# Routing weights inside the routed-attention loop; self-attention and expert routing in one loop, with a gather list by one-hot products

**Profile.** How to read it: one execution, slowest core, us unless ns; L and a number is a source line. 1 busy time by engine, 2 the same in 40 slices (tenths; PEclk the granted TensorE clock), 3 DMA queues, 4 the chain that set the end, 5 groups by cost and what they waited for, 6 DMA issues and landing times. The chain is left out here.

```text
span 1957.1 us, 44492 instructions
## 1 busy us (share of the span) xinstructions
PE 1716.8 (88%) x17430; PEld 1281.7 (65%) x17430; DVE 1020.2 (52%) x2765; ACT 576.5 (29%) x1344; POOL 288.6 (15%) x335
## 2 busy tenths in 40 slices
PE   4999999589997659999999997999998540999997
PEld 2767676489996535555555543777776440999997
DVE  3666666356673445666666664666666630111111
ACT  2545555234442111000000002555554320111111
POOL 1010100146553000000000001101010005122212
PEclk9999999689998769999999998999999755999999
DMA  3101010600000010000000001110132043666662
GB/s 107 34 23 34 24 39 21 172 3 3 3 3 8 1 30 1 0 0 0 0 0 0 0 0 33 34 32 26 34 109 88 21 137 117 203 179 184 184 173 73
DMA packets 63074, 104.45 MB, mean 53 GB/s; under 512 B 7728, under 2 KB 40624, under 8 KB 62896
## 3 DMA queue, kind: packets, MB, share of 16 engines
q1 hardware_dynamic: 55744, 93.48, 15.2%
q0 software_dynamic: 7152, 8.43, 2.6%
HBM read 86.22 MB, written 16.59 MB: 53 GB/s over the span
## 5 line engine op out<-in xcount | busy, mean ns | idle before, releaser
L1252 PE MATMUL switch_m_ps<-switch_held_wqkv,switch_xnT 128*128 128x384 f32 x1024 | 358.8, 489 | 1.0 <-ACT switch_xnT L1292 1.0
L1252 PEld LDWEIGHTS switch_m_ps<-switch_held_wqkv,switch_xnT 128*128 128x128 f32 x1024 | 189.8, 191 | 139.8 <-issue 45.1
L1331 DVE SCALAR_TENSOR_TENSOR switch_qkv<-switch_m_ps,held_route,switch_qkv 128x384 f32<-128x384 f32 x240 | 148.1, 617 | 115.5 <-PE switch_m_ps L1252 114.8
L1793 PEld LDWEIGHTS moe_h_ps<-moe_xsT,moe_w 128*128 128x128 f32 x1248 | 146.5, 193 | 1.9
L385 PE MATMUL x_turn_ps<-res_ident,x_probs 128*128 128x128 f32 x1024 | 143.7, 276 | 4.1 <-DVE x_probsT L523 2.4
L1793 PE MATMUL moe_h_ps<-moe_xsT,moe_w 128*128 128x128 f32 x1248 | 146.6, 276 | 0.0
L1357 DVE SCALAR_TENSOR_TENSOR res_x<-switch_o_ps,held_route,res_x 128x256 f32 (+1 forms) x256 | 123.8, 484 | 34.8 <-PE switch_o_ps L1279 19.7
L1803 PE MATMUL moe_y_ps<-moe_held_w,moe_hiddenT 128*128 x624 | 141.0, 379 | 0.0
L385 PEld LDWEIGHTS x_turn_ps<-res_ident,x_probs 128*128 128x128 f32 x1024 | 118.7, 141 | 32.0 <-issue 19.5
L357 PE MATMUL x_stage_ps<-x_ctxT,x_weights_wk 128*128 128x512 f32 x256 | 130.5, 634 | 7.7 <-ACT x_queries L433 3.0
L1279 PE MATMUL switch_o_ps<-switch_held_wo,switch_headT 128*128 128x512 f32 x256 | 130.2, 602 | 0.6 <-ACT switch_headT L1312 0.4
(11 more groups left out here) (273 smaller groups left out, 2601.3 us busy)
## 6 DMA issues: line engine op xcount, KB each, us to landing
moe_w<-in_L_ffn_w SPq DMA_DIRECT2D x39, 1024.0 KB, 4.9
x_ctxT<-in_ctx_T SPq DMA_DIRECT2D x32, 512.0 KB, 3.9
moe_held_w<-in_L_ffn_w SPq DMA_DIRECT2D x1, 8192.0 KB, 29.0
rows<-gate_zeros SPq DMA_DIRECT2D x1, 5031.0 KB, 20.0
moe_xs<-rows SPq DMA_DIRECT2D x39, 129.0 KB, 2.1
res_x<-in_x SPq DMA_DIRECT2D x2, 1024.0 KB, 6.9
switch_held_wo<-in_L_ffn_o_proj SPq DMA_DIRECT2D x1, 2048.0 KB, 17.7
out<-res_x SPq DMA_DIRECT2D x1, 2048.0 KB, 24.8
```

The source lines that it names most:

```text
L1252: mm = nc.tensor.matmul(m_ps[e % M_BANKS][:, 0:3 * FFN_HEAD], xnT[p][:, k, :], wqkv[:, e, k, :], start=k == 0, stop=k == KC - 1)
L1331: ins = nc.vector.scalar_tensor_tensor(qkv[p][:, :], product, weight, qkv[p][:, :], ALU.mult, ALU.add)
L1793: mm = nc.tensor.matmul(h_ps[n][:, f * P:(f + 1) * P], w1[j % EXPERT_WEIGHTS][:, k, at:at + P], xsT[j % 2][:, k, :], start=k == 0, stop=k ...
```

**Starting point.**

- measured time, median of 3 (range): 1960.45 us (1959.63 to 1964.77)
- span of the profiled execution, granted TensorE clock: 1957.1 us, 0.930 of full speed
- its own time, busy PE / DVE / ACT / POOL: 1716.8 / 1020.2 / 576.5 / 288.6 us
- PE share of the span: 88%
- first expert product `moe_h_ps` (L1793), all 39 tiles: 146.6 us
- second expert product `moe_y_ps` (L1803), all 39 tiles: 141.0 us
- `moe_w` load, 39 of 1024 KB, us to landing: 4.9
- `rows<-gate_zeros`, 5031 KB, us to landing: 20.0

**Reference program.**

```python
# block 3: routed attention, E = 16 experts, head 128
logits = l2norm(flat, -1) @ l2norm(sim_matrix, 0) - sigmoid(gates)
gated  = relu(logits); mask = gated > 0            # rows with no active expert take their top 2
rw     = softmax(where(mask > 0, gated, -inf))     # the routing weights
q, k, v = einsum('btc,ech,bte->bth', x, {q,k,v}_proj, rw)
out    = einsum('bth,ehc,bte->btc', causal_attention(q, k, v), o_proj, rw)

# block 5: self-attention on the rows themselves
scores = softmax(einsum('bld,bmd->blm', x, x), axis=1)   # over l, the scores being symmetric
return einsum('blm,bmd->bld', scores, x)

# block 6: mixture of 8 experts, hidden 1024, top 2
gate_probs = softmax(einsum('bnd,de->bne', x, gate_w))
top_k_probs, top_k_idx = top_k(gate_probs, 2)            # weights: divided by their sum
h      = gelu(einsum('bnd,edf->benf', x, w1))
output = einsum('bne,bend->bnd', comb, einsum('benf,efd->bend', h, w2))
```

**Modification.** In block 3 the stage `switch_router` goes. Its loads start in the stage before; `switch_attention` computes the logits of a tile (step L) right behind its turning (steps n, X), six tiles ahead of the attention. The weights are worked out in five batches of 2, 4, 4, 4 and 2 tiles, 26 small DVE steps a batch: those of the first batch before the first projection, the others two behind each expert's projection. Reciprocal square roots move from ACT and DVE to a power on POOL. Loops over tiles are written out.

Blocks 5 and the router of 6 become `self_and_route`, a loop over 8 pairs of tiles with its own order on each engine: scores and sums are made in 64x64 halves without a mask, rows are divided by the sum on ACT, and each pair's normalised rows are stored to HBM, turned and multiplied by the gate in the same loop. The table of zeros, the scatter and the scans go. Places come from matmuls of the chosen experts with ones; the list of source rows, output rows and weights for each place of each tile comes from comparisons that make one-hot tables (`in_tile`, `in_place`) and 32 matmuls on them. `moe_experts` fetches each tile's rows by an indirect DMA on POOL, four tiles ahead, and there are 40 tiles instead of 39.

```diff
 def load_switch(sp, res, a):
 
+    sp.dma_start(res.sim[:], a["L0_ffn_sim_matrix"].rearrange("(k p) e -> p k e", p=P)).then_inc(res.switch_loaded, 16)
...
-def switch_router(nc, res, a):
-
...
-                dve_step(nc.vector.tensor_tensor(res.route[:], score[:], wide(best), ALU.mult))
-
-
-
-
-
 SWITCH_ORDER = ["M0", "n", "M1", "a", "M2", "M3", "b", "M4", "M5", "p", "M6", "M7", "c", "M8", "d", "M9", "o0", "M10",
-                "o1", "M11", "o2", "M12", "o3", "X", "M13", "o4", "M14", "o5", "M15", "o6", "o7"]
+                "o1", "M11", "o2", "M12", "o3", "X", "M13", "o4", "M14", "o5", "L", "M15", "o6", "o7"]
 M_BANKS, O_BANKS = 4, 2
 O_PER = 2
+PAIRS_OUT = EXPERTS // O_PER
+ROUTE_AHEAD = 6
+ROUTED = [(0, 2), (2, 6), (6, 10), (10, 14), (14, 16)]
+ROUTE_STEPS = 26
+
+
+def switch_steps():
+
+
+    for u in range(2):
+        yield from ((u, "n", 0), (u, "X", 0), (u, "L", 0))
+    for s in range(ROUTE_STEPS):
+        yield 0, "r", s
+    for e in range(EXPERTS):
+        yield 0, "M", e
+        if e < 4 * 3 and e % 3 == 0:
+            yield from ((2 + e // 3, "n", 0), (2 + e // 3, "X", 0))
+        elif e < 4 * 3 and e % 3 == 1:
+            yield 2 + e // 3, "L", 0
+    for t in range(TILES):
+        batch = [b for b, (first, last) in enumerate(ROUTED) if first == t + 2]
+        for what in SWITCH_ORDER:
+            if what[0] == "M":
+                if t + 1 < TILES:
+                    yield t + 1, "M", int(what[1:])
+                for b in batch:
+                    for s in (2 * int(what[1:]), 2 * int(what[1:]) + 1):
+                        if s < ROUTE_STEPS:
+                            yield b, "r", s
+            elif what in "nXL":
+                if t + ROUTE_AHEAD < TILES:
+                    yield t + ROUTE_AHEAD, what, 0
+            else:
+                yield t, what[0], int(what[1:] or 0)
...
+                settled(nc.gpsimd.memset(minus_half[:], -0.5), s_half, 1)
+                pool.wait_ge(res.switch_loaded, 16 * SWITCH_LOADS)
+                nc.gpsimd.tensor_tensor(sim_sq[:], sim[:], sim[:], ALU.mult).then_inc(s_simsq, 1)
+                pool.wait_ge(s_var, 1)
+                nc.gpsimd.tensor_tensor(res.rstd[:, :, 0], var_eps[:], minus_half[:], ALU.pow).then_inc(s_rstd, 1)
+                pool.wait_ge(s_rstd, 1)
+                settled(nc.gpsimd.tensor_tensor(row_norm[:], res.rstd[:, :, 0], res.rstd[:, :, 0], ALU.mult),
+                        s_row_norm, 1)
+                settled(nc.gpsimd.tensor_tensor(row_norm[:], row_norm[:], res.mean_var[:, :, 1], ALU.mult),
+                        s_row_norm, 2)
+                settled(nc.gpsimd.tensor_scalar(row_norm[:], row_norm[:], float(DIM), TINY, ALU.mult, ALU.add),
+                        s_row_norm, 3)
+                pool.wait_ge(s_simsum, 1)
+                settled(nc.gpsimd.tensor_tensor(sim_norm[:], sim_norm[:], minus_half[:, 0:EXPERTS], ALU.pow), s_sim, 1)
+                for k in range(KC):
+                    nc.gpsimd.tensor_tensor(sim[:, k, :], sim[:, k, :], sim_norm[:], ALU.mult).then_inc(s_sim, 1)
+                nc.gpsimd.tensor_tensor(row_norm[:], row_norm[:], minus_half[:], ALU.pow).then_inc(s_row_norm, 1)
 
...
+                def logit(u):
+                    pe.wait_ge(s_xnT, u + 1)
+                    pe.wait_ge(s_sim, KC + 1)
+                    for k in range(KC):
+                        mm = nc.tensor.matmul(b_ps[:, 0:EXPERTS], xnT[:, u, k, :], sim[:, k, :],
+                                              start=k == 0, stop=k == KC - 1)
+                    mm.then_inc(s_logit, 1)
+
+                def project(u, e):
                     if e == 0:
                         pe.wait_ge(s_xnT, u + 1)
-                    pe.wait_ge(s_added, EXPERTS * u + e + 1)
+                    after(pe, s_added, EXPERTS * u + e - M_BANKS + 1)
                     for k in range(KC):
-                        mm = nc.tensor.matmul(m_ps[e % M_BANKS][:, 0:3 * FFN_HEAD], xnT[p][:, k, :], wqkv[:, e, k, :],
+                        mm = nc.tensor.matmul(m_ps[e % M_BANKS][:, 0:3 * FFN_HEAD], xnT[:, u, k, :], wqkv[:, e, k, :],
                                               start=k == 0, stop=k == KC - 1)
                     mm.then_inc(s_m, 1)
 
...
+                def routes(b):
+
+
+                    first, last = ROUTED[b]
+                    shape = [P, last - first, EXPERTS]
...
+                    dve.wait_ge(s_dots, last)
+                    dve.wait_ge(s_row_norm, 4)
+                    dve_step(nc.vector.tensor_tensor(w_logits, dots[:, first:last, :], wide(row_norm[:, first:last]),
+                                                     ALU.mult))
+                    yield
+                    dve_step(nc.vector.tensor_tensor(w_logits, w_logits, gates[:].unsqueeze(1).to_broadcast(shape),
+                                                     ALU.subtract))
+                    yield
+                    source, ranks = w_logits, rank[:].unsqueeze(1).to_broadcast(shape)
+                    for chosen in (w_one, w_two):
+                        dve_step(nc.vector.tensor_reduce(w_peak, source, AX.X, ALU.max))
+                        yield
+                        dve_step(nc.vector.tensor_tensor(w_score, source, wide(w_peak), ALU.is_equal))
+                        yield
+                        dve_step(nc.vector.tensor_tensor(w_score, w_score, ranks, ALU.mult))
+                        yield
+                        dve_step(nc.vector.tensor_reduce(w_best, w_score, AX.X, ALU.max))
+                        yield
+                        dve_step(nc.vector.tensor_tensor(chosen, ranks, wide(w_best), ALU.is_equal))
+                        yield
+                        if chosen is w_one:
...
+                for t, what, n in switch_steps():
+                    if what == "n":
+                        after(dve, s_turn, t - 1)
+                        normalise(nc, res, xn[t % 2][:, :], t).then_inc(s_xn, 1)
+                    elif what == "r":
+                        if n == 0:
+                            routing_now = routes(t)
+                        next(routing_now)
+                    elif what == "M":
+                        project(t, n)
...
-def self_attention(nc, res, a):
+MOE, HIDDEN, CHOSEN = 8, 1024, 2
+FC = HIDDEN // P
+
+
+ROW_TILES = -(-((CHOSEN * TOKENS + MOE * (P - 1)) // P) // 2) * 2
+ROWS = ROW_TILES * P
+BELOW_ALL_LOGITS = 1.0e30
+ITEMS = CHOSEN * TILES
+ITEMS_AT_ONCE = 8
+
+
+SELF_ORDER = {
+    "tensor": "out.-2 turn.0 turns.-4 logit.-5 score.0".split(),
+    "scalar": "rows.4 copies.1 keep.0 exp.5 copy.6".split(),
+    "vector": "inv.5 stats.4 aggr.4 norm.7 peak.6 norms.3 add.5".split(),
+    "pool": "eps.-3 rstd.-3".split(),
+}
+
...
+def self_and_route(nc, res, a, rows, out):
+
 
...
                 sp.dma_start(before[:], a["before"]).then_inc(s_w, 16)
+                sp.dma_start(lower[:].rearrange("p a b -> p (a b)"), a["lower"].to_broadcast([P, MOE * MOE])).then_inc(s_w, 16)
                 sp.dma_start(tile_row[:], a["tile_row"].to_broadcast([P, ROW_TILES])).then_inc(s_w, 16)
+                sp.dma_start(places[:], a["places"].to_broadcast([P, P])).then_inc(s_w, 16)
                 sp.dma_start(token[:], a["token"]).then_inc(s_w, 16)
-                sp.wait_ge(s_zero, 2)
-
-                sp.dma_start(rows.rearrange("(t p) d -> p t d", p=P),
-                             zeros[:, :].unsqueeze(1).to_broadcast([P, ROW_TILES, ROW])).then_inc(s_zeroed, 16)
-                sp.dma_start(out.rearrange("(t p) d -> p t d", p=P), res.x[:]).then_inc(s_begun, 16)
-                sp.wait_ge(s_w, 80)
-                sp.wait_ge(s_zeroed, 16)
-                sp.wait_ge(s_begun, 16)
+                table, target = (m.rearrange("(t p) d -> p t d", p=P) for m in (rows, out))
+                for u in range(PAIRS_OF_TILES):
+                    sp.wait_ge(s_x, u + 1)
+                    sp.dma_start(pair_of(target, u), pair_of(res.x, u)).then_inc(s_begun, 16)
+                    sp.wait_ge(s_normed, u + 1)
+                    sp.dma_start(pair_of(table, u), pair_of(normed, u)).then_inc(s_rows, 16)
+                sp.wait_ge(s_begun, 16 * PAIRS_OF_TILES)
+                sp.wait_ge(s_rows, 16 * PAIRS_OF_TILES)
+
...
+                def step(what, u):
+                    these = slice(PAIR * u, PAIR * (u + 1))
+                    if what == "eps":
+                        pool.wait_ge(s_aggr, PAIR * (u + 1))
+                        nc.gpsimd.tensor_scalar(var_eps2[:, these], mean_var[:, these, 1], LN_EPS, None,
+                                                ALU.add).then_inc(s_var2, 1)
+                    elif what == "rstd":
+                        pool.wait_ge(s_var2, u + 1)
+                        nc.gpsimd.tensor_tensor(rstd2[:, these], var_eps2[:, these], minus_half[:, these],
+                                                ALU.pow).then_inc(s_rstd2, 1)
+
+                nc.gpsimd.memset(minus_half[:], -0.5).then_inc(s_half, 1)
```

(154 more changed lines are left out.)

741 lines of the change are left out of this document (276 added, 465 removed).

**Forecast.** The prediction took dependent steps and stage boundaries to set the time where TensorE is starved, and TensorE to bound the routed-attention loop and experts. Its sum was 1960 - 33 - 29 + 7 = 1905 us, range 1875 to 1935.

**Outcome.** The edit saved 3.9% of the run time.

The changed kernel takes 1887.57 us, median of 4 runs (1881.43 to 1887.80), against 1961.70 us (1959.63 to 1964.77) for the kernel before in the same session: ratio 0.9613, 95% interval 0.9589 to 0.9637. The profiled executions differ by 1957.1 - 1885.7 = 71.4 us.

The account below looks back on a forecast made before the run.

Parts of the forecast that it names:

- Block 3: Router work moved into the routed-attention loop: 40 us gained up to the first sum, minus 7 in the loop, net 33.
- the first weighted sum: Start of the routed-attention stage: first sum 20 us after the stage began, where it took 60; a gain of 40.
- the price inside the loop: Logit matmuls moved into the TensorE-limited routed-attention loop: about 0.5 us for each of 14 tiles, minus 7.
- VectorE has room for the other four batches of routing steps: Routed-attention loop: TensorE is the limit there, so VectorE can take these steps; only the logit matmuls were charged, 7 us.
- Self-attention and gate logits: Blocks 5 and 6: 43 + 34 = 77 us become one pipelined loop of 73 us.
- fill and drain: Start and end of the loop shared by self-attention and second router: 17 us.
- the pair: Loop shared by self-attention and second router: each of 8 pairs of tiles takes about 7 us.
- Places and list: Stretch behind the gate logits, before the experts: 65 us become about 40.
- The first gather: Between the finished list and the expert tiles: three us for the first indirect fetch of rows.
- The fortieth tile: Expert part, bound by TensorE: one more tile adds 7 us; the gathers hide on POOL.
- The way to slower: Expert part: gathers behind waiting scatters on POOL, tiles 3 us late, 120 us in all, about 2025; slower given 0.05.

**Why the prediction was right, and where its terms were off.**

**Main cause.** The kernel went from 1961.7 to 1887.6 us because work was moved out of stretches that TensorE did not limit (it was busy 24 of 56 us, 49 of 77 and 1.5 of 65) or that work was shortened. Block 3 gives 26 us: with the router's work on all sixteen tiles put in front of the first projection, in the same new code, the kernel took 1911.2 us and 24 of the 26 were gone. The loop shared by self-attention and gate logits gives 31 us: with the gate pass held back behind self-attention, same instructions, the stretch grew by 15.8 us, so half of the 31 needs the overlap and the clock that comes with it; the other half stays, most of it because the gate pass itself is shorter (22 us against 34). The gather list in place of the scatter gives 24 us, and the expert part gives 9 back. No run changed the list alone; its share is read from the traces, and agrees with the 44 us that were still missing when block 3 alone was changed (30.8 + 24.0 - 9.4 = 45.4).

**Block 3: net 33 us were predicted, 26 measured.** The way there was seen rightly: the first weighted sum was put about 20 us after the start of the stage (22 measured; 677.88 against 716.11 in the kernel before), that is 38 us gained where 40 were forecast. What was too small is the price inside the loop. The prediction took 0.5 us of TensorE for the logits of each of 14 tiles, 7 us; 38.2 - 26.0 = 12.2 us are measured from the first sum to the start of self-attention. In the running loop the 0.5 us held: from first sum to first sum a tile takes 28.95 us with turning and logits in it and 28.28 us in the last four, which have neither, so 0.67 us for both; before, with the turning alone, it was about 28.5. The miss is tile 0. Four tiles are normalised, turned and multiplied between its projections, which takes 6.8 us more up to the first sum of tile 1 (30.35 against 23.53), where the prediction had 2. There the order puts each turning right behind the normalising it needs, so TensorE waits 1.03 us for VectorE in each of three of them, and the first of the four ran at a granted clock of 0.50. Whether normalising one projection earlier would save these waits was not tried. Tiles 1 to 15 cost 3.6 us more together, the tail 0.4, and 1.4 us fall in block 4, which the change does not touch; that part is not explained.

The prediction said that VectorE has room for the other four batches of routing steps. That held: a tile whose projections carry 26 of them takes 28.95 or 28.96 us, as the tiles next to it do.

What the removed stage boundary gives is hidden in the sum. With all tiles in front, the new front took 59.8 us from the first step of block 3 to the last weight, and the old router 49.3, as a tile took 2.53 us instead of 1.75. Even so block 3 and 4 together were 2.2 us faster than before, because the 8.0 us between the last weight and the first sum were gone and the loop was 4.8 us shorter.

**Self-attention and gate logits: 73 us predicted, 46.3 measured.** This is the step that was off most. The estimate was 7 us for a pair and 17 to fill and drain. The pairs came every 3.2 to 3.6 us, and what is left of the 46.3 us beside eight of them at 3.4, 19 us, is about the fill and drain predicted: the mis-sized term is the pair. Seven us is what TensorE takes for a pair at a granted clock of 0.50: turning 1.12, scores 1.12, products 1.97, second turning 1.09 and logits 1.71 add up to 7.0 (an estimate from rows of the changed kernel's first pairs and of the pass held back). The loop did not run at that clock. The mean of 0.79 is made of 0.50 until the third pair and in the last 4 us, and 1.00 between. Engines of the changed kernel by stretch, in the order PE, PEld, DVE, ACT, POOL, then the clock:

```profile
1506.00:1512.00 6.00, 4.53 (x56) 3.05 (x56) 4.61 (x17) 3.78 (x14) 1.99 (x4) 1.00 0.13 44
1512.00:1518.00 6.00, 5.68 (x68) 4.26 (x68) 5.82 (x22) 4.91 (x15) 1.71 (x4) 1.00 0.52 173
1518.00:1524.00 6.00, 6.00 (x72) 4.97 (x70) 5.55 (x20) 4.77 (x17) 1.09 (x4) 1.00 0.42 140
```

VectorE and TensorE are both nearly full there, so neither alone bounds the loop. The kernel before had shown both paces: in self-attention alone a pair took 5.3 us at 0.50 and 3.6 at 1.00. In the run with the gate pass held back the clock of that pass was 0.50, and four turnings took 1.09 us where they take 0.60 in the shared loop.

**Places and list: 40 us predicted, 43.6 measured** from the logits to the first turning of an expert tile (64.9 before). Inside, most terms held: VectorE steps to the places ten (7.3), counting matmuls 8 us (7.9), one-hot tables six (6.1), the 32 list matmuls 13 (13.9). The first gather was put at 3 us and took 8.3: a stage boundary, the issue on POOL and the way through the queue stand between the list and the first turning. TensorE in the changed kernel, by timeline:

```profile
1541.51 6.97 PE L1532 MATMUL self_turn_ps<-self_both,res_ones 128*128 128x120 f32 x32
1558.07 13.94 PE L1538 MATMUL self_turn_ps<-self_tagged,self_in_place 128*128 128x80 f32 x64 [9.59 <-DVE self_in_place L1694]
1580.33 0.66 PE L1777 MATMUL moe_x_ps<-res_ident,moe_xs 128*128 128x128 f32 x2 [8.32 <-DMA moe_xs<-rows,moe_held_source]
```

The list still runs at half clock and nearly alone: 13.94 us of matmuls at a granted clock of 0.50, with VectorE at work only in the first 4.4. What went is the scatter. Its issues on POOL in the kernel before, the first and the last of 32:

```profile
1610.10 1.45 POOL L1638 DMA_INDIRECT rows<-gate_copy,gate_slots  x1 [131.86 <-DVE gate_slots L1710]
...
1649.81 0.96 POOL L1638 DMA_INDIRECT rows<-gate_copy,gate_slots  x1 [0.30 <-issue]
```

They take 40.7 us one behind the other (31.2 busy). From the last place worked out to the first turning of an expert tile it was 48.4 us; with tables, list and gather it is 28.3.

**The fortieth tile: 7 us predicted, 7.24 measured.** Results follow each other in 7.24 or 7.25 us. With 39 tiles the stretch from the first to the last result was 271.76 us instead of 278.54, 6.8 us less; it would be 7.24 but for one tile of that run that took 7.71. The expert part is 9.4 us longer than before and not 7.2; 1.2 of the rest is a slower first tile (13.36 against 12.12 us from its first matmul to its result), where the clock was 0.77 over ten us against 0.91 before, and 0.9 the end behind the last result.

**The way to slower did not come.** The prediction's strongest case for a slower kernel had each gather stand behind a scatter on POOL and every tile start 3 us late. Gathers do stand behind scatters, and take 5.3 us to land, but they are issued four tiles ahead and tiles follow each other in 7.24 us before and after.

The sum came out inside the range, 1905 us predicted and 1887.6 measured, partly by luck, as errors of opposite sign met: 27 us too pessimistic on the shared loop, 7 and 4 too optimistic on block 3 and the list, 2 on the expert part. A further 3 us were gained between the first turning and the first product of the expert part (2.4 us instead of 5.1), which had no term of their own. With the shared loop put right alone, the same sum would have given 1878, too low by 9.

**What to carry to other kernels.**

A stage in which TensorE is busy 40% is worth moving into a loop bound by TensorE, but not for its whole length: of the 57 us between the start of block 3 and the first sum 38 went, and 12 came back later. What stays to pay is what must come before the first iteration, what is put in where the loop has nothing else to overlap, and TensorE's own time for it in each iteration (about 0.5 us for the logits here). For a loop that merges two passes, add up each engine at both levels of the clock; here TensorE's 7 us a pair at 0.50 and the 3.4 us measured at 1.00 lie a factor of two apart. In a sum for a new stage, give the boundary and the first indirect DMA a term of their own: here 8.3 us.

**What the hardware showed that was not expected.**

A power on POOL is dear by column. In the changed kernel, timeline of POOL at the start of block 3:

```profile
660.63 2.90 POOL L1115 TENSOR_TENSOR res_rstd<-switch_var_eps,switch_minus_half 128x16 f32<-128x16 f32 x1 [1.06 <-DVE switch_var_eps L1315]
663.61 0.21 POOL L1117 TENSOR_TENSOR switch_row_norm<-res_rstd 128x16 f32<-128x16 f32 x1
...
664.53 2.90 POOL L1124 TENSOR_TENSOR switch_sim_norm<-switch_sim_norm,switch_minus_half 128x16 f32<-128x16 f32 x1
...
667.86 2.91 POOL L1127 TENSOR_TENSOR switch_row_norm<-switch_row_norm,switch_minus_half 128x16 f32<-128x16 f32 x1
```

2.90 us for 16 columns, where a product of the same size takes 0.21; for 2 columns it took 0.73. The first two are waited for: VectorE stands idle 2.35 us for the first before it can normalise, and TensorE 3.25 us for the product behind the second before its first logits. The third ends at 670.77, before the logits that the first routing step at 671.85 also needs.

A stretch can be full of matmul records and still run at half clock: in the gate pass held back, TensorE was busy 20.28 of 22 us with products of 8 columns and turnings, and the granted clock stayed at 0.50, that is 1.2 GHz. It had fallen from 1.00 at about 1523.5, before that pass, with TensorE idle since 1521.9. In the changed kernel it fell from 1.00 to 0.50 at 1533, in the last gate turnings and logits, while TensorE was busy all the time from 1531 to 1534. The Trainium skill (TensorE: Matmul & The Clock Gate, The HAM clock gate) says that the gate sets the clock by how busy TensorE has been lately, and names 1.2 and 2.4 GHz as its levels. The two levels agree with the traces (0.50 here, 1.00 in the expert part). Busy time as the profile's records count it did not bring the clock back in these 22 us, and did not hold it at 1533.
